# Attention scores of a head pair on separate 64-row halves, one block of scores per unit, sums in whole steps

### What does this kernel compute?

```python
q = x @ Wq.T + bq;  k = x @ Wk.T + bk;  v = x @ Wv.T + bv      # x: layernormed input
qk = einsum('bhqd,bhkd->bhqk', q, k) / sqrt(512)
p = softmax(qk, axis=-1) * triu(ones((512, 512)))
z = einsum('bhqk,bhkd->bhqd', p, v).reshape(16, 512, 128)
x1 = embedded + layernorm(layernorm(x + z) * gamma + beta)
out = x1 + layernorm(ternary_linear(gelu(ternary_linear(layernorm(x1), w_up)), w_down))
```

### What was edited?

The keys and queries of the second head of a pair move to rows 64 to 111, with its maximum and ones rows behind them; the zeros go. A matmul now reads 48 or 50 rows, starting at row 0 or row 64. Scores for the maximum of both heads go to one block of two PSUM banks, and one VectorE instruction reduces both; the two banks no longer have semaphore counts of their own. TensorE's order within a unit becomes scores, transposed scores, sums, and then the rest; a sum step is issued whole in every second unit, where half a step was issued in each. The setup loses the clearing of the key rows and loads the rows of ones in 4 transfers, where it had 16.

```diff
-ROWS_ALL = 2 * ROWS
-ROWS_M = ROWS_ALL + 4
+ROW_TILE = 64
+ROWS_M = ROWS + 2
...
-        scores = [ctx.enter_context(nc.psum_tensor(f"scores{n}", [P, S], F32)) for n in range(2)]
+        scores = ctx.enter_context(nc.psum_tensor("scores", [P, 2, S], F32))
...
-        k_rows = [sb(f"k_rows{n}", [P, H, S], BF16) for n in range(2)]
+        k_rows = [sb(f"k_rows{n}", [P, PAIRS, S], BF16) for n in range(2)]
...
-            w, half = (s - LAG) // 2, s % 2
+            if s % 2:
+                return None
+            w = (s - LAG) // 2
...
                 for hp in range(2):
-                    h = 2 * pair + hp
-                    last = nc.tensor.matmul(scoresT[s % 2][:, hp, :], k_rows[b.buf][0:ROWS_M, h, kt * P:(kt + 1) * P],
-                                            q_rows[b.buf][0:ROWS_M, pair, :], start=True, stop=True)
+                    r = ROW_TILE * hp
+                    last = nc.tensor.matmul(scoresT[s % 2][:, hp, :], k_rows[b.buf][r:r + ROWS_M, pair, kt * P:(kt + 1) * P],
+                                            q_rows[b.buf][r:r + ROWS_M, pair, :], start=True, stop=True)
...
-                    wait(pe, sm["max_done"], b, 2 * UNITS, 2 * u - 1 + hp)
-                nc.tensor.matmul(max_bank(b, u, hp), q_rows[b.buf][0:ROWS_ALL, pair, qt * P:(qt + 1) * P],
-                                 k_rows[b.buf][0:ROWS_ALL, 2 * pair + hp, :], start=True, stop=True
-                                 ).then_inc(sm["scores_ready"], 1)
+                    wait(pe, sm["max_done"], b, UNITS, u)
+                for hp in range(2):
+                    r = ROW_TILE * hp
+                    last = nc.tensor.matmul(max_banks(b, u)[:, hp, :], q_rows[b.buf][r:r + ROWS, pair, qt * P:(qt + 1) * P],
+                                            k_rows[b.buf][r:r + ROWS, pair, :], start=True, stop=True)
+                last.then_inc(sm["scores_ready"], 1)
...
                     if units_of_max(i, s):
-                        max_unit(*units_of_max(i, s), 0)
+                        max_unit(*units_of_max(i, s))
+                    if has(i, "attend"):
+                        score_unit(i, s)
 
                     late = s % 16 == LAG
                     if step_of(i, s) and not late:
                         sum_step(*step_of(i, s))
-                    if units_of_max(i, s):
-                        max_unit(*units_of_max(i, s), 1)
...
-                    if has(i, "attend"):
-                        score_unit(i, s)
                     if step_of(i, s) and late:
                         sum_step(*step_of(i, s))
...
-                        for hp in range(2):
-                            wait(dve, sm["scores_ready"], b, 2 * UNITS, 2 * u + hp + 1)
-                            nc.vector.tensor_reduce(neg_max[:, 2 * (u // T) + hp, u % T:u % T + 1], max_bank(b, u, hp),
-                                                    AX_X, ALU.max, negate=True).then_inc(sm["max_done"], 1)
+                        wait(dve, sm["scores_ready"], b, UNITS, u + 1)
+                        nc.vector.tensor_reduce(neg_max[:, 2 * (u // T):2 * (u // T) + 2, u % T], max_banks(b, u)[:, :, :],
+                                                AX_X, ALU.max, negate=True).then_inc(sm["max_done"], 1)
...
-                nc.vector.memset(k_rows[n][0:ROWS_ALL, :, :].bitcast(F32), 0.0).then_inc(sm["k_zeroed"], 1)
```

More of the change, by code:

```diff
@@ L132, in build @@
         exponents = sb("exponents", [P, 3, T])
-        one_rows = sb("one_rows", [4, 2, S], BF16)
+        one_rows = sb("one_rows", [2, PAIRS, S], BF16)
         w_nat = sb("w_nat", [P, 3, D])
@@ L196, in build @@
         o_sb = sb("o_sb", [P, T, D])
-        names = """weights_in ff_in consts_set ident_set ident_made ones_made one_rows_set one_rows_made one_rows_in
-            k_zeroed values_zeroed w_transposed w_copied bv_done abs_done abs_summed thr_done neg_done
+        names = """weights_in ff_in consts_set ident_set ident_made ones_made one_rows_made one_rows_in
+            values_zeroed w_transposed w_copied bv_done abs_done abs_summed thr_done neg_done
             tern_done diff_done ternary_done ffT_done ffT_copied""".split()
@@ L251, in early, with max_banks @@
             return b.reg is None and b.offset == 0 and u < LEAD
-        def max_bank(b, u, hp):
-            return scoresT[1][:, hp, :] if early(b, u) and u % 2 else scores[hp][:, :]
+        def max_banks(b, u):
+            return scoresT[1] if early(b, u) and u % 2 else scores
         def step_of(turn, s):
-            w, half = (s - LAG) // 2, s % 2
+            if s % 2:
+                return None
+            w = (s - LAG) // 2
             if w < 0:
-                return (turn.plus(-1), w + STEPS, half) if has(turn, "post") else None
-            return (turn, w, half) if has(turn, "attend") else None
+                return (turn.plus(-1), w + STEPS) if has(turn, "post") else None
+            return (turn, w) if has(turn, "attend") else None
         @block.sync
@@ L278, in _ @@
             for n in range(2):
-                for pair in range(PAIRS):
-                    sp.dma_start(k_rows[n][ROWS_ALL:ROWS_M, 2 * pair:2 * pair + 2, :], one_rows[:, :, :]
-                                 ).then_inc(sm["one_rows_in"], DMA)
+                for hp in range(2):
+                    r = ROW_TILE * hp + ROWS
+                    sp.dma_start(k_rows[n][r:r + 2, :, :], one_rows[:, :, :]).then_inc(sm["one_rows_in"], DMA)
             def shift_out(b, g):
@@ L290, in shift_out @@
                 for hp in range(2):
-                    r = ROWS_ALL + 2 * hp
+                    r = ROW_TILE * hp + ROWS
                     sp.dma_start(q_rows[b.buf][r:r + 2, 4 * g:4 * g + 4, :],
@@ L334, in body @@
                     wait(sp, sm["scoresT_ready"], i, UNITS, UNITS, setup)
-                    if prep.reg is None and prep.offset < 2:
-                        sp.wait_ge(sm["k_zeroed"], prep.offset + 1)
                     for which, rows in ((0, q_rows), (1, k_rows)):
                         for hp in range(2):
[L339 to L342, removed]
+                            sp.dma_start(rows[prep.buf][ROW_TILE * hp:ROW_TILE * hp + ROWS, :, :],
                                          part_dram[which].rearrange("(r hp) k q -> hp k r q", hp=2)[hp]
@@ L385, in score_unit @@
                     pe.wait_ge(sm["ffT_copied"], 1)
-                    pe.wait_ge(sm["one_rows_in"], DMA * 2 * PAIRS)
-                    wait(pe, sm["max_done"], b, 2 * UNITS, 2 * LEAD)
+                    pe.wait_ge(sm["one_rows_in"], DMA * 4)
+                    wait(pe, sm["max_done"], b, UNITS, LEAD)
                 if s % 16 == 0:
@@ L391, in score_unit, with max_unit, sum_step @@
                 for hp in range(2):
-                    h = 2 * pair + hp
-                    last = nc.tensor.matmul(scoresT[s % 2][:, hp, :], k_rows[b.buf][0:ROWS_M, h, kt * P:(kt + 1) * P],
-                                            q_rows[b.buf][0:ROWS_M, pair, :], start=True, stop=True)
+                    r = ROW_TILE * hp
+                    last = nc.tensor.matmul(scoresT[s % 2][:, hp, :], k_rows[b.buf][r:r + ROWS_M, pair, kt * P:(kt + 1) * P],
+                                            q_rows[b.buf][r:r + ROWS_M, pair, :], start=True, stop=True)
                 last.then_inc(sm["scoresT_ready"], 1)
-            def max_unit(b, u, hp):
+            def max_unit(b, u):
                 pair, qt = u // T, u % T
-                if u == 0 and hp == 0:
+                if u == 0:
                     wait(pe, sm["rows_loaded"], b, 4 * DMA, 4 * DMA)
                 if early(b, u):
-                    if u == 1 and hp == 0:
+                    if u == 1:
                         pe.wait_ge(sm["ffT_copied"], 1)
-                    wait(pe, sm["max_done"], b, 2 * UNITS, 2 * u - 3 + hp)
+                    wait(pe, sm["max_done"], b, UNITS, u - 1)
                 else:
-                    wait(pe, sm["max_done"], b, 2 * UNITS, 2 * u - 1 + hp)
-                nc.tensor.matmul(max_bank(b, u, hp), q_rows[b.buf][0:ROWS_ALL, pair, qt * P:(qt + 1) * P],
-                                 k_rows[b.buf][0:ROWS_ALL, 2 * pair + hp, :], start=True, stop=True
-                                 ).then_inc(sm["scores_ready"], 1)
-            def sum_step(b, w, half):
+                    wait(pe, sm["max_done"], b, UNITS, u)
+                for hp in range(2):
+                    r = ROW_TILE * hp
+                    last = nc.tensor.matmul(max_banks(b, u)[:, hp, :], q_rows[b.buf][r:r + ROWS, pair, qt * P:(qt + 1) * P],
+                                            k_rows[b.buf][r:r + ROWS, pair, :], start=True, stop=True)
+                last.then_inc(sm["scores_ready"], 1)
+            def sum_step(b, w):
                 quad, kt = w // T, w % T
@@ L417, in sum_step @@
                 first, final = i == 0 and kt == 0, i == 1 and kt == T - 1
[L418 to L423, removed]
-                    for j in range(4):
```

(28 more changed lines are left out.)

### What did one profiled run look like?

How to read it: one execution, slowest core, us unless ns; L and a number is a source line. 1 busy time by engine, 2 the same in 40 slices (tenths; PEclk the granted TensorE clock), 3 DMA queues, 4 the chain that set the end, 5 groups by cost and what they waited for, 6 DMA issues and landing times.

```text
span 1223.3 us, 28679 instructions
## 1 busy us (share of the span) xinstructions
PE 1094.7 (89%) x8941; PEld 443.6 (36%) x8941; DVE 904.8 (74%) x2010; ACT 846.9 (69%) x1234; POOL 699.0 (57%) x1275
## 2 busy tenths in 40 slices
PE   2589999999999799979999699996999999999824
PEld 0223334344343334324343343433343443433222
DVE  5787987878888587857888488885878788785131
ACT  2127677877777677766778577775787877777832
POOL 5223364757567385745848275672857575645542
PEclk9869999999999899989999899998999999999966
DMA  3341414041232314040141402323140412200000
GB/s 111 69 105 46 103 39 97 24 107 40 77 75 63 82 35 106 24 124 25 44 106 29 106 20 79 73 63 72 46 105 20 110 32 73 60 28 3 27 9 9
DMA packets 100795, 75.38 MB, mean 62 GB/s; under 512 B 8544, under 2 KB 100448, under 8 KB 100640
## 3 DMA queue, kind: packets, MB, share of 16 engines
q1 hardware_dynamic: 100640, 73.43, 24.1%
HBM read 39.19 MB, written 34.08 MB: 60 GB/s over the span
## 4 chain that ended last, share of the span: by engine, by line
PE 81%; DVE 8%; issue 4%; ACT 4%; POOL 3%; DMA 0%; SPq 0%; ACTq 0%; POOLq 0%; DVEq 0%
PE scores L408 21%; PE scoresT L393 16%; PE sums L425 14%; PE sums L435 7%; PE sums L429 6%; PE misc L485 5%; PE misc L517 4%; DVE neg_max L800 4%; PE misc L475 2%; PE misc L493 1%; PE misc L441 1%; PE misc L527 1%; PE misc L500 1%; PE misc L531 1%; ACT hT L621 1%
## 5 line engine op out<-in xcount | busy, mean ns | idle before, releaser
L800 DVE TENSOR_REDUCE neg_max<-scores 128x1 f32<-128x512 f32 x1000 | 667.9, 686 | 205.2 <-PE scores L408 201.1
L672 ACT ACTIVATE probs<-scoresT 128x1024 f32<-128x1024 f32 x512 | 514.2, 1021 | 164.4 <-PE scoresT L393 163.1
L922 POOL TENSOR_SCALAR_AFFINE_SELECT diag<-probs 128x256 f32<-128x256 f32 x512 | 210.8, 413 | 351.8 <-ACT probs L672 336.9
L408 PE MATMUL scores<-k_rows,q_rows 96*128 96x512 bf16 x1000 | 386.7, 390 | 25.3 <-DVE neg_max L800 11.7
L393 PE MATMUL scoresT<-q_rows,k_rows 100*128 100x512 bf16 x1024 | 308.1, 382 | 2.1 <-ACT probs L672 2.1
L425 PE MATMUL sums<-probs,one_only 128*32 128x512 f32 (+3 forms) x2048 | 192.9, 449 | 26.5 <-issue 23.0
L408 PEld LDWEIGHTS scores<-k_rows,q_rows 96*128 96x128 bf16 x1000 | 96.3, 96 | 323.6 <-DVE neg_max L800 143.4
L393 PEld LDWEIGHTS scoresT<-q_rows,k_rows 100*128 100x128 bf16 x1024 | 96.2, 100 | 109.1 <-issue 56.1
L435 PE MATMUL sums<-probs,v_one 128*32 128x128 f32 (+2 forms) x1536 | 119.6, 383 | 0.0
L429 PE MATMUL sums<-diag,v_only 128*32 128x128 f32 x2048 | 107.6, 282 | 0.0
L425 PEld LDWEIGHTS sums<-probs,one_only 128*32 128x32 f32 x2048 | 41.0, 108 | 129.8 <-issue 90.2
(11 more groups left out here) (144 smaller groups left out, 1181.0 us busy)
## 6 DMA issues: line engine op xcount, KB each, us to landing
part_dram<-parts SPq DMA_DIRECT2D x192, 128.0 KB, 2.3
q_rows<-part_dram SPq DMA_DIRECT2D x32, 384.0 KB, 5.3
k_rows<-part_dram SPq DMA_DIRECT2D x32, 384.0 KB, 8.0
x_in<-in_L_attn_embedded_dram SPq DMA_DIRECT2D x16, 256.0 KB, 2.8
xn_dram<-xn SPq DMA_DIRECT2D x16, 256.0 KB, 2.2
x_res<-in_L_attn_embedded_dram SPq DMA_DIRECT2D x16, 256.0 KB, 7.8
xn_res<-xn_dram SPq DMA_DIRECT2D x16, 256.0 KB, 8.9
out_dram<-o_sb SPq DMA_DIRECT2D x16, 256.0 KB, 2.4
```

Of the source, the lines that this page charges most:

```text
L408: nc.tensor.matmul(max_bank(b, u, hp), q_rows[b.buf][0:ROWS_ALL, pair, qt * P:(qt + 1) * P], k_rows[b.buf][0:ROWS_ALL, 2 * pair + hp, :], ...
L672: nc.scalar.activation(probs[s % RING][:, :, :], scoresT[s % 2][:, :, :], ACT.Exp, scale=INV_SQRT_S).then_inc(sm["exp_done"], 1)
L800: nc.vector.tensor_reduce(neg_max[:, 2 * (u // T) + hp, u % T:u % T + 1], max_bank(b, u, hp), AX_X, ALU.max, negate=True).then_inc(sm["max ...
L922: nc.gpsimd.affine_select(out=diag[s % RING][:, :, :], in_=probs[s % RING][:, :, kt * P:(kt + 1) * P], compare_op=ALU.is_ge, fill=0.0, bas ...
```

### How long did it take before?

| What | Value |
|---|---|
| median of three runs | 1230.2 us |
| span of the profiled execution | 1223.3 us |
| TensorE matmul busy | 1094.7 us (89%) |
| VectorE busy | 904.8 us (74%) |
| of that the maxima, L800 | 667.9 us, 1000 records of 686 ns on average |
| ScalarE busy | 846.9 us (69%) |
| of that the exponentials, L672 | 514.2 us, 512 records of 1021 ns on average |
| GpSimd busy | 699.0 us (57%) |
| chain that ended last | TensorE 81%, VectorE 8%, issue 4%, ScalarE 4%, GpSimd 3% |

### Faster or slower?

Run time went up by 2.4%.

The changed kernel takes 1258.2 us (median of 4 runs, 1253.4 to 1261.6) against 1228.5 us, a ratio of 1.0239 with a 95% interval of 1.0192 to 1.0287: 2.4% slower, where 1205 us, 2% faster, was forecast, and still inside the stated range of 1130 to 1270. Times are medians of executions in the fast state; one slow execution of a later run, 1229.8 us at a lower clock, is left out.

The account below looks back on a forecast made before the run. TensorE was taken to set the pace before, the closed chain of scores and maximum after. Two units at 3.93 instead of 4.06 us give 33 us over 256 pairs, 25 with edges: 1205 us, range 1130 to 1270.

Parts of the forecast that it names:

- Two matmuls on separate 64 rows overlap: Transposed scores on TensorE: a pair costs an estimated 0.22 us instead of 0.43, four pairs 0.87 instead of 1.93.
- The route named as the strongest to a slower time: Row halves do not overlap: two units take 4.57 us, the time about 1355 us; slower in all had chance 0.28.
- The loop of scores, maximum and handing back takes 1.75 us: Chain closing each unit with one block of scores: 0.43 us to maximum start, 1.22 maximum, about 0.1 handing back.
- A whole sum step takes 1.22 us in place of 1.35: Sums on TensorE: issued whole, a step takes about 1.22 us, because the second start falls away.
- The saving of TensorE alone: Overlapping pairs and whole sum steps together save 1.1 us of the 4.06 us that two units take.
- Projections in the sum units and other work add 0.42 us: Two units: 0.27 us of projections in sum units and 0.15 of VectorE or ScalarE work delaying the chain; 3.93 total.
- the extras: Time two units take beyond the closed chain: 0.27 us of projections plus 0.15 of other VectorE or ScalarE work.
- the 2 us a batch that were forecast: Gain from two units taking 3.93 instead of 4.06 us: 33 us over 256 such pairs, lowered to 25 for edges.

### Why was the prediction wrong?

**The main cause of the measured outcome is the new place of the transposed scores in TensorE's queue.** The change moved them from the end of a unit to a place ahead of its sums, projections and feed-forward matmuls. (A batch is 32 units, a unit one pair of heads and one tile of 128 queries or keys.) The transposed scores wait for ScalarE's exponential of two units earlier; once a batch ScalarE is away for 4.5 us (gelu and two table loads), and TensorE, which works in program order, then holds up matmuls that need nothing more from ScalarE, and through them the next scores and VectorE's maxima. With the transposed scores alone put back at the end, the changed kernel took 1211.0 us in place of 1258.2, which is 1.3% faster than the kernel before; with that move alone made in the kernel before, it took 1323.7 us in place of 1227.0. All other parts of the change together thus gain about 17 us, and the move costs 47. That 1258.2 us lies inside the stated range of 1130 to 1270 is luck: the range holds no price for this move.

Point by point:

- *Two matmuls on separate 64 rows overlap.* Right: a pair adds 0.22 us to the chain where it added 0.43. The Trainium skill, "TensorE: Matmul & The Clock Gate", part on packing small matmuls, states that small matmuls at different tile positions of the array run concurrently. The trace agrees: two cost what one cost before. The route named as the strongest to a slower time, that the halves do not overlap (1355 us), did not occur; the slower time came by a step that the prediction had not priced.
- *The loop of scores, maximum and handing back takes 1.75 us, and two units without other work 3.51 us.* Right: 0.43 from scores to maximum, 1.22 us for the maximum over 1024 columns, 3.47 us for two units in the chain. Two such units took 3.38 us before the change (3.28 by the prediction's terms), so without other work the change does not make them faster.
- *A whole sum step takes 1.22 us in place of 1.35.* Right, 1.22; and putting half steps back into the changed kernel cost 14 us more. The saving of TensorE alone, given as 1.1 us, is 1.2 by the terms it is added from (1.06 and 0.13); nothing else was worked out from it.
- *Projections in the sum units and other work add 0.42 us, so two units take 3.93.* **This step failed.** Away from the turns of the program's loop a batch takes 68.4 us, 4.28 for two units, so the extras are 0.81 us. The term was made from the work of the engines (0.27 of projections and 0.15 of delay, for which the prediction shows no row); the change of order in TensorE's queue was given no price, nor was a fall of TensorE's clock. What the order costs a batch shows when it is undone alone: the 32 units take 63.89 us from first to last exponential in place of 67.76, 3.9 us a batch or 0.24 for two units. Against the 65.42 us of the kernel before, that is a gain of 1.5 us, near the 2 us a batch that were forecast. With what lies between the batches, undoing it gains 46.7 us over 15 batches, 3.1 each, since a part of the 3.9 is lost again at the turns of the loop. The extras are 0.58 us with the old order; why they are still 0.16 above the forecast stays open, and no run gave the scores a second block.

How the 3.9 us split by cause is partly open. By place, 0.59 us lie between the exponentials of units 0 and 2, 1.07 between those of units 2 and 9, 2.10 between 9 and 10 and 0.11 behind. One part is the stand itself, 2.28 us at unit 1, with VectorE idle 2.70 us behind it (0.78 with the old order); between 200 and 1000 us TensorE waited 26.2 us for exponentials at its transposed scores, and 2.7 with the old order. Another is the clock: in the changed kernel it fell to 1.2 GHz for 3.4 us near unit 10 of nearly every batch, with the old order in 2 batches only; between the first exponentials of the first and the last batch that makes 106.8 us at half clock and 61.4 with the old order. Repeating matmuls in the gap behind unit 9 took 1.46 us off unit 9 to 10, but half clock then came at the start of many batches, where 1.53 us were added, so the batch stayed at 67.76 us. The price of a fall is put at some 1.5 us from this; it is an estimate, since no run took the fall away with all else unchanged.

A stop of TensorE at each of the four turns of the program's loop, 7 to 9 us, is in the kernels before and after alike (34.3 and 32.6 us in all) and explains nothing of the difference. It goes when repeated matmuls lengthen the loop's body, whether they stand behind unit 9 (1219.9 us in place of 1258.2) or behind unit 21 (1227.6 us). With the old order and the repeated matmuls together the changed kernel takes 1186.2 us, 3.5% less than before.

### What carries over to other kernels?

On an engine that works in program order, price a moved instruction by the latest moment at which its operand comes, and by all that stands behind it; in this kernel, the matmuls that waited for ScalarE's long block belonged behind the work that needed nothing more from ScalarE. When an added piece of work makes a kernel faster, read where the time went before naming the cause: here the sum of the stages within a batch was the same, and the gain lay at the loop's turn.

### What did the runs show of the hardware that was not expected?

- The granted clock of TensorE fell to 1.2 GHz for 3.4 us after a stretch in which the engine was busy 5.65 of 7.80 us and no single wait was longer than 1.50 us.
- Twelve more matmuls in each of the two batches of the loop's body took away a stop of TensorE of up to 9.17 us at the loop's turn. The Trainium skill, "Runtime: NRT & Kernel Launch", section on instruction fetch mechanics, states that a taken branch to a target outside the window of fetched instructions stops the engine for a transfer. The trace agrees with a stop ("issue", no releaser), and of 1258 us the repeated matmuls took away 31 or 38, by where they stood; whether the length of the body is what matters, and whether fetching is the cause of the stop, was not tested by itself.
